# Attention on one core: order of maxima, values and scores within a slot of TensorE's program

## The chip, the cores and the metric

The kernel runs on one core of a Trainium2 chip. A core has TensorE (PE in the profile, its weight loads PEld), VectorE (DVE), ScalarE (ACT), GpSimd (POOL) and SyncE (SP, which here starts the transfers). The metric is the device time of one execution in microseconds (us), the median of three runs.

## The reference

Two blocks in a row; each is a layer normalisation, an attention-like part times a gate, and a residual. The change touches only the causal attention of the first block, for batch 8, 1024 positions, 16 heads of 16:

```python
q, k = _rope(q, k)
scores = jnp.einsum('bqhd,bkhd->bhqk', q, k) * scale
causal = jnp.triu(jnp.ones((S, S), dtype=bool), k=1)
scores = jnp.where(causal, -jnp.inf, scores)
attn = jax.nn.softmax(scores, axis=-1)
out = jnp.einsum('bhqk,bkhd->bqhd', attn, v).reshape(B, S, H * Dh)
```

Everything else (a soft mixture of experts, a linear attention with retrieval, a gated sparse layer) is the same in both kernels.

## The kernel before

`program` calls nine stages one after the other; `attend` is the second. It takes 32 steps, each with 4 heads of one batch element (2 pairs `r` of 2 heads `par`; the two heads of a pair use the upper and the lower half of TensorE's rows). All operands stay in on-chip memory; q, k and v of a step are loaded three steps ahead.

The softmax needs the row maximum before the exponential. It is found by a separate pass, a step or so earlier, and goes into the scores by the matmul itself: the negated maximum, split in three parts of 16 bits, is put as three further rows beside q, against rows of ones beside k. So a step has these pieces, and each has 18 units (`NU`), one for each **slot** of TensorE's program:

- **Scores** (S, `scores`, L615): the products of keys and queries of unit n, two heads, 128 x 1024, into one of two buffers `at_st`. They wait until the exponential of unit n-2 is done.
- **Exponential** (ScalarE, `exp`, L696): `at_pt` from `at_st`, one instruction a unit. On the blocks of the diagonal GpSimd then zeroes the masked half (L567).
- **Values** (V, `values`, L632): `at_pt` times v, added up in `at_o`, a single buffer of PSUM. They do not stand in every slot: `values_at` lists them for slots 5, 6, 8, 11, 12, 13, 15, 17, 19 and 20, where 18, 19, 20 are slots 0, 1, 2 of the step after.
- **Maxima** (M, `max_scores`, L591 and L598): the same products once more, with queries on the partitions, for a later step, into three buffers `at_sm`, which VectorE reduces (L731, L733), two reductions a unit. Unit m waits until the first reduction of unit m-1 is done (`sm_read`). In slot n it is unit 12+n of the next step for n below 6, and unit n-6 of the step after that from then on (`AHEAD` = 12).
- **The turn** (T, `turn_max`, L606), once in a step, in slot 10: eight transposes bring the finished maxima of the next step from the partitions to a row. They write into `at_o`, which is free only between the two halves of the values: after `copy_out(s, 0)` (ScalarE, L691, which takes the first half out), and before the values of slot 11 begin the second. ScalarE copies the turned rows to `at_nmt` (`copy_max`, L686), TensorE waits for that copy ahead of the values of slot 11 (`nm_copied`), and SyncE spreads the rows to q (`put_max`, L515).

Each engine has its own program, in a fixed order; they meet only at semaphores. ScalarE's order around the turn is what it must be read against:

```python
exp(s, n)
if n == 9:
    copy_out(s, 0)
if n == turn_at and ahead > 0:
    copy_max(s + 1)
```

So ScalarE does exponential 9, the copy of the first half, exponential 10, the copy of the turned maxima, exponential 11. The copy of the second half, `copy_out(s, 1)`, stands behind exponential 3 of the next step, and the values of slot 5 wait for it.

A step's program on TensorE begins at slot 3 (`lag`) and ends at slot 2 of the next. 28 steps stand in a hardware loop (`Fori`), four to an iteration, and the last four are written out.

Of the kernel before, what the change touches and what calls it, by code (L numbers as in the profile page):

```python
# [379 lines left out]
def max_products(kind, arg):  # L380

    if kind == "own":
        return [(i, P * i, P, P * x) for x, i in enumerate(arg)]
    if kind == "all":
        return [(arg, 0, 512, 0)]
    long, short = arg
    if long == 2:
        return [(2, 0, 256, 0), (6, 512, 256, 256)]
    if long == 3:
        return [(3, 0, 384, 0), (5, 512, 128, 384)]  # L390
    return [(7, 512, 384, 0), (1, 0, 128, 384)]
# [12 lines left out]
def attend(nc, qk_parts, v_c, eye_bf, eye_half, mask_q, o_t):  # L404
# [7 lines left out]

    UNITS, MAXU = exp_units(), max_units()
    QUADS = sorted({(q0 // 512, j) for unit in UNITS for _, j, q0, _, _ in unit})
    NQ = len(QUADS)
    NB, NP = 4, 9
# [6 lines left out]
    values_order = [q for n in sorted(values_at) for q in values_at[n]]  # L423
    FIRST = values_order.index((1, 0))
    freed = [max(values_order.index((q0 // 512, j)) for _, j, q0, _, _ in unit) + 1 for unit in UNITS]
    OWN = [n for n, unit in enumerate(UNITS) if any(q0 == P * j for _, j, q0, _, _ in unit)]
    own_blocks = [sum(q0 == P * j for _, j, q0, _, _ in unit) for unit in UNITS]
    NO = sum(own_blocks)
    lag = 3
    with Phase(nc, "at") as ph:  # L430
# [48 lines left out]
        def steps(eng, step):  # L479

            with eng.Fori(0, B - 1) as b:
                for g in range(NB):
                    step(b, b * NB + g, g, 2)
            for g in range(NB):
                step(B - 1, (B - 1) * NB + g, g, min(2, NB - 1 - g))
# [94 lines left out]
        @block.tensor  # L580
        def _(pe):
            pe.wait_ge(const_in, 3 * 16)
            pe.wait_ge(const_set, 5)

            def max_scores(s, u, m):
                kind, arg, r = MAXU[m]

                pe.wait_ge(*sm_read(s * 2 * NU + 2 * m - 1))
                for x, (i, k0, w, at) in enumerate(max_products(kind, arg)):
                    for par in range(2):  # L590
                        mm = pe.matmul(sm[(2 * m + par) % 3][:, at:at + w], qs[u][half(par, ROWS), r, i * P:i * P + P],  # L591
                                       ks[u][half(par, ROWS), r, k0:k0 + w], start=x == 0 or kind == "rest",
                                       stop=kind != "own", skip_group_check=True)
                if kind == "own":
                    for a in range(2):
                        for par in range(2):
                            bank = sm[(2 * m + par) % 3][:, :].rearrange("p (x n) -> p x n", n=P)
                            mm = pe.matmul(bank[:, :, 64 * a:], spread[half(par, 64), a], causal[half(par, 64), a, :, 64 * a:],  # L598
                                           start=False, stop=a == 1, skip_group_check=True)
                mm.then_inc(sm_done.sem, 1)  # L600

            def turn_max(s):
                pe.wait_ge(*nm_ready(s + 1))
                pe.wait_ge(*o_copied(s * 2 - 1))
                for i in range(TILES):
                    mm = pe.transpose(tr[0:NMAX * G, i * P:i * P + P], nm3[:, PLACE[i], :], ident[:, :])  # L606
                mm.then_inc(nm_turned.sem, 1)

            def scores(s, u, n):
                if n == 0:  # L610
                    pe.wait_ge(*nm_in(s + 1))
                pe.wait_ge(*exp_done(s * NU + n - 1))
                for r, j, q0, w, at in UNITS[n]:
                    for par in range(2):
                        mm = pe.matmul(st[n % 2][:, par, at:at + w], ks[u][half(par, 64), r, j * P:j * P + P],  # L615
                                       qs[u][half(par, 64), r, q0:q0 + w], start=True, stop=True, skip_group_check=True)
                mm.then_inc(st_done.sem, 1)

            def values(s, u, quad):
                c, j = quad  # L620
                ends = [where[c, j, r][0] for r in range(2)]
                if j == 0 and c == 0:
                    pe.wait_ge(*v_spread(s + 1))
                    pe.wait_ge(*o_copied(s * 2))
                if j == 0 and c == 1:
                    pe.wait_ge(*o_copied(s * 2 + 1))
                pe.wait_ge(*exp_done(s * NU + ends[1] + 1))
                if j >= 4 * c:
                    pe.wait_ge(*own_done(s * NO + sum(own_blocks[:ends[1] + 1])))
                for h in range(G):  # L630
                    n, q0, w, at = where[c, j, h // 2]
                    mm = pe.matmul(o[h * VP:h * VP + VP, q0 - 512 * c:q0 - 512 * c + w], vs[u][:, j, h],  # L632
                                   pt[n % NP][:, h % 2, at:at + w], start=j == 0,
                                   stop=quad == values_order[-1 if c else FIRST - 1], skip_group_check=True)
                mm.then_inc(pv_done.sem, 1)

            def slot(s, u, n, ahead, tail):

                scores(s, u, n)
                of, m = (1, AHEAD + n) if n < NU - AHEAD else (2, n - NU + AHEAD)  # L640
                to = (u + of) % NB
                if ahead >= of:
                    if of == 2 and m == 0:
                        pe.wait_ge(*loaded[to](tail(of)))
                    max_scores(s + of, to, m)

            def step(b, s, u, ahead):
                times = lambda of: (b if u + of < NB else b + 1) + 1
                for n in range(lag, NU):
                    slot(s, u, n, ahead, times)  # L650
                    if n == turn_at and ahead > 0:
                        turn_max(s + 1)
                    if n == turn_at + 1 and ahead > 0:
                        pe.wait_ge(*nm_copied(s + 2))
                    for quad in values_at.get(n, ()):
                        values(s, u, quad)
                for n in range(lag):
                    if ahead > 0:
                        slot(s + 1, (u + 1) % NB, n, ahead - 1, None)
                    for quad in values_at.get(NU + n, ()):  # L660
                        values(s, u, quad)

            pe.wait_ge(*loaded[0](1))
            for m in range(NU):
                max_scores(0, 0, m)
            pe.wait_ge(*loaded[1](1))
            for m in range(AHEAD):
                max_scores(1, 1, m)
                if m == 7:
                    turn_max(0)  # L670
            pe.wait_ge(*nm_copied(1))
            for n in range(lag):
                slot(0, 0, n, 2, None)
            steps(pe, step)

        @block.scalar
# [1701 lines left out]
```

## Time and profile before

| | us |
|---|---|
| median of three runs | 4970.26 |
| lowest and highest | 4951.91, 4983.78 |
| the profiled execution | 4958.4 |
| its span | 4956.8 |
| TensorE busy | 4289.4 (87%) |
| VectorE busy | 3147.1 (63%) |
| ScalarE busy | 1721.6 (35%) |
| attention, steady stretch | 403 to 1365, that is 962.0 |

The span is what the trace holds, from the first instruction to the last; the execution's time is 1.6 us longer. Shares are averages over all nine stages. The attention fills about a fifth of the span, and each of its 31 steps in the steady stretch takes some 31 us. Only what happens there bears on the change.

### The profile page before, as it was taken

The page shows a single profiled execution, that of the slowest core. Times are in us where ns is not written, and L with a number is a line of the kernel's source. Part 1 is how long each engine was busy: PE and PEld are TensorE (multiplying, and loading weights), DVE is VectorE, ACT ScalarE, POOL GpSimd, SP SyncE. Part 2 cuts the span into 40 slices and gives each one's busy share as a digit, 9 for nine tenths or more (in the row PEclk, how much of TensorE's full clock was granted, in tenths as well). Part 3 has the DMA queues.
Part 4 walks back from the last instruction along what each step waited for, and adds up shares of the span by engine and source line. Part 5 has one row for each costly group of instructions (what it writes and reads, how often), then busy time and mean ns, then how long its engine had stood idle before and what let it go on. Part 6 is the DMA issues. An engine that isn't in the chain of part 4 may idle for free. (4 is left out here: it accounts for less than half of the span.)

```text
span 4956.8 us, 84858 instructions
## 1 busy us (share of the span) xinstructions
PE 4289.4 (87%) x25520; PEld 2841.5 (57%) x25520; DVE 3147.1 (63%) x6264; ACT 1721.6 (35%) x2921; POOL 1318.5 (27%) x1350
## 2 busy tenths in 40 slices
PE   7758888888868888779989989988888888699998
PEld 3434444444435655569978868864444444377776
DVE  5657777777735344334434456657777777588887
ACT  4424666566643233345521134420000000133333
POOL 3431222222212131200000022222222222277776
PEclk9977999999988998889999989999999999899999
DMA  5673444444322222122257634442222222111111
GB/s 182 223 189 60 79 76 78 73 80 75 61 88 84 76 91 83 66 97 104 79 169 236 214 117 144 143 130 62 67 60 68 60 64 64 41 51 51 55 54 50
DMA packets 399756, 475.89 MB, mean 96 GB/s; under 512 B 92289, under 2 KB 302977, under 8 KB 398530
## 3 DMA queue, kind: packets, MB, share of 16 engines
q1 hardware_dynamic: 397378, 464.88, 33.2%
q0 software_dynamic: 2176, 8.39, 0.5%
q8 instruction: 118, 1.93, 0.2%
q14 instruction: 84, 0.69, 0.0%
HBM read 269.66 MB, written 201.88 MB: 95 GB/s over the span
## 5 line engine op out<-in xcount | busy, mean ns | idle before, releaser
L696 ACT ACTIVATE at_pt<-at_st 128x1024 f32<-128x1024 f32 x576 | 572.7, 1024 | 363.4 <-PE at_st L615 363.0
L733 DVE TENSOR_REDUCE at_parts<-at_sm 128x4 f32<-128x512 f32 x640 | 412.6, 687 | 140.7 <-PE at_sm L598 107.2
L591 PE MATMUL at_sm<-at_ks,at_qs 48*128 48x128 f32 (+3 forms) x2304 | 310.7, 351 | 166.3 <-DVE at_parts L731 75.6
L1843 POOL TENSOR_TENSOR rt_qx<-rt_qkT,rt_hm 128x1024 f32<-128x1024 f32 x128 | 241.2, 1906 | 670.1 <-PE rt_p_a L1866 609.3
L567 POOL TENSOR_SCALAR_AFFINE_SELECT at_pt<-at_pt 128x256 f32<-128x256 f32 x512 | 198.9, 406 | 827.6 <-ACT at_pt L696 824.4
L731 DVE TENSOR_REDUCE at_parts<-at_sm 128x1 f32<-128x512 f32 x512 | 330.0, 686 | 95.7 <-PE at_sm L591 95.5
L632 PE MATMUL at_o<-at_pt,at_vs 128*32 128x512 f32 (+3 forms) x3072 | 337.6, 528 | 18.9 <-ACT at_nmt L686 18.4
L591 PEld LDWEIGHTS at_sm<-at_ks,at_qs 48*128 48x128 f32 x2304 | 201.7, 206 | 258.8 <-DVE at_parts L731 114.9
L1874 PE MATMUL rt_p_r<-rt_st,rt_qkT 128*128 (+3 forms) x640 | 277.2, 531 | 68.2 <-DVE rt_acc L1984 65.7
L1984 DVE SCALAR_TENSOR_TENSOR rt_acc<-rt_p_r,rt_gt,rt_acc 128x128 f32<-128x128 f32 x896 | 304.6, 349 | 25.0
L887 POOL TENSOR_TENSOR di_lg<-di_lg,di_mb 128x1024 f32<-128x1024 f32 x64 | 166.0, 2633 | 544.1 <-ACT di_mb L990 544.1
L615 PEld LDWEIGHTS at_st<-at_qs,at_ks 64*128 64x128 f32 x1536 | 144.7, 194 | 281.1 <-ACT at_pt L696 144.4
L615 PE MATMUL at_st<-at_qs,at_ks 64*128 64x512 f32 (+3 forms) x1536 | 280.5, 403 | 17.4 <-issue 14.9
L1866 PE MATMUL rt_p_a<-rt_qx,rt_qkT 128*128 128x512 f32 x512 | 262.2, 602 | 2.9 <-DVE rt_asb L1961 2.9
L950 PE MATMUL di_sl<-di_xs,di_lg 128*128 128x257 f32 x1024 | 251.6, 401 | 12.2 <-ACT di_lg L995 12.2
L918 PE MATMUL di_pl<-di_sn_t,di_xt 128*128 128x512 f32 x512 | 246.7, 630 | 1.5 <-DMA di_xt<-s_xn_t 1.0
L1938 ACT ACTIVATE rt_onT<-rt_p_w 128x256 f32<-128x256 f32 x64 | 24.5, 383 | 624.6 <-PE rt_p_w L1922 624.6
L1324 PE MATMUL mx_pc<-mx_eos,mx_ect 128*128 (+1 forms) x1024 | 235.0, 382 | 0.0
L950 PEld LDWEIGHTS di_sl<-di_xs,di_lg 128*128 128x128 f32 x1024 | 201.2, 202 | 48.0 <-ACT di_lg L995 12.6
L2191 PE MATMUL sw_p_m<-sw_w1r,sw_xnr 128*128 128x512 f32 x768 | 200.2, 410 | 26.0 <-DVE sw_h L2270 25.9
L1874 PEld LDWEIGHTS rt_p_r<-rt_st,rt_qkT 128*128 128x128 f32 x640 | 100.0, 189 | 192.6 <-DVE rt_acc L1984 99.8
L2208 PE MATMUL sw_p_r<-sw_w2r,sw_hr 128*128 128x256 f32 x1536 | 202.8, 289 | 8.6 <-POOL sw_hr L2141 8.6
(233 smaller groups left out, 8734.7 us busy)
## 6 DMA issues: line engine op xcount, KB each, us to landing
s_qk_parts<-pr_part_t SPq DMA_DIRECT2D x64, 512.0 KB, 4.5
s_ec_t<-di_ect SPq DMA_DIRECT2D x64, 512.0 KB, 2.6
mx_ect<-s_ec_t SPq DMA_DIRECT2D x64, 512.0 KB, 3.6
at_qs<-s_qk_parts SPq DMA_DIRECT2D x192, 128.0 KB, 4.3
at_ks<-s_qk_parts SPq DMA_DIRECT2D x192, 128.0 KB, 6.2
s_o_t<-at_ot SPq DMA_DIRECT2D x64, 256.0 KB, 2.1
mx_ot<-s_o_t SPq DMA_DIRECT2D x64, 256.0 KB, 3.8
s_v<-pm_vp SPq DMA_DIRECT2D x64, 256.0 KB, 2.2
```

Source lines behind the costliest of these rows:

```text
L591: mm = pe.matmul(sm[(2 * m + par) % 3][:, at:at + w], qs[u][half(par, ROWS), r, i * P:i * P + P], ks[u][half(par, ROWS), r, k0:k0 + w], st ...
L615: mm = pe.matmul(st[n % 2][:, par, at:at + w], ks[u][half(par, 64), r, j * P:j * P + P], qs[u][half(par, 64), r, q0:q0 + w], start=True, s ...
L632: mm = pe.matmul(o[h * VP:h * VP + VP, q0 - 512 * c:q0 - 512 * c + w], vs[u][:, j, h], pt[n % NP][:, h % 2, at:at + w], start=j == 0, stop ...
L696: ac.activation(pt[n % NP][:, :, :], st[n % 2][:, :, :], ACT.Exp, scale=DH ** -0.5).then_inc(exp_done.sem, 1)
L731: ve.tensor_reduce(parts[:, h, at:at + 1], bank[:, :], AX.X, ALU.max).then_inc(sm_read.sem, 1)
L733: ve.tensor_reduce(parts[:, h, at:at + 3 * step_of + 1:step_of], bank[:, :].rearrange("p (x n) -> p x n", n=P), AX.X, ALU.max).then_inc(sm ...
L918: mm = pe.matmul(pl[n % 2][:, 4 * c2:4 * c2 + 4], xt[u][:, n, c], sn_t[:, c, c2 * 512:c2 * 512 + 512], start=c == 0, stop=c == 1)
L950: mm = pe.matmul(sl[:, m % 2, 0:D + 1], lg[u][:, n, m * P:m * P + P], xs[u][:, n], start=n == 0, stop=n == N - 1)
L1843: ins = gp.tensor_tensor(qx[:, i % 2, 8 * c:8 * c + 8], qkT[:, i % 4, c].unsqueeze(1).broadcast_to((P, 8, P)), hm[:, :].unsqueeze(2).broad ...
L1866: pe.matmul(p_a[m % 2][:, :, :], qkT[:, i % 4, 2 + m // 2], qx[:, i % 2, 4 * m:4 * m + 4], start=True, stop=True).then_inc(a_made.sem, 1)
L1874: pe.matmul(p_r[c][:, 0:n], qkT[:, i % 4, c], src, start=True, stop=True).then_inc(r_made.sem, 1)
L1984: ins = ve.scalar_tensor_tensor(out=acc[:, i % 2, c], in0=src, scalar=g, in1=acc[:, i % 2, c], op0=ALU.mult, op1=ALU.add)
```

## The change

In each slot the scores now come last. Before, a slot was scores, maxima, (turn), values. Now it is maxima, (turn), values, scores. The order of the units within each kind, all waits, the buffers and the programs of the other engines stay as they are.

```diff
-            def slot(s, u, n, ahead, tail):
-
-                scores(s, u, n)
+            def ahead_max(s, u, n, ahead, tail):
+
                 of, m = (1, AHEAD + n) if n < NU - AHEAD else (2, n - NU + AHEAD)
                 to = (u + of) % NB
                 if ahead >= of:
...
                 for n in range(lag, NU):
-                    slot(s, u, n, ahead, times)
+                    ahead_max(s, u, n, ahead, times)
                     if n == turn_at and ahead > 0:
                         turn_max(s + 1)
                     if n == turn_at + 1 and ahead > 0:
                         pe.wait_ge(*nm_copied(s + 2))
                     for quad in values_at.get(n, ()):
                         values(s, u, quad)
+                    scores(s, u, n)
                 for n in range(lag):
                     if ahead > 0:
-                        slot(s + 1, (u + 1) % NB, n, ahead - 1, None)
+                        ahead_max(s + 1, (u + 1) % NB, n, ahead - 1, None)
                     for quad in values_at.get(NU + n, ()):
                         values(s, u, quad)
+                    if ahead > 0:
+                        scores(s + 1, (u + 1) % NB, n)
```

The start, ahead of the first step, is turned in the same way.

TensorE's program at slot 10 of the first step, before. `at_st0` holds the scores of even slots, `at_st1` those of odd ones; L606 is the turn, REGISTER_ALU rows make the number that a wait compares with.

```order
L615 MATMUL at_st0<-at_qs0,at_ks0 128x512 x2
L588 REGISTER_ALU
L591 MATMUL at_sm2<-at_ks2,at_qs2 128x512
L591 MATMUL at_sm0<-at_ks2,at_qs2 128x512
L603 REGISTER_ALU
L604 REGISTER_ALU
L606 MATMUL at_o<-at_ident,at_nm3 12x128 x8
L612 REGISTER_ALU
L615 MATMUL at_st1<-at_qs0,at_ks0 128x512 x2
```

The scores of slot 10 (`at_st0`) come first, the turn is behind them, and the scores of slot 11 follow it. The same place now:

```order
L615 MATMUL at_st1<-at_qs0,at_ks0 128x512 x2
L588 REGISTER_ALU
L591 MATMUL at_sm2<-at_ks2,at_qs2 128x512
L591 MATMUL at_sm0<-at_ks2,at_qs2 128x512
L603 REGISTER_ALU
L604 REGISTER_ALU
L606 MATMUL at_o<-at_ident,at_nm3 12x128 x8
L612 REGISTER_ALU
L615 MATMUL at_st0<-at_qs0,at_ks0 128x512 x2
```

The turn stands behind the scores of slot 9 (`at_st1`), and those of slot 10 behind the turn. The kinds of rows are the same, and each scores row holds the unit before.

TensorE's program from there to the values of slot 11 (L632, the wait for the copy of the turned maxima is at the row ahead of them), before:

```order
L615 MATMUL at_st1<-at_qs0,at_ks0 128x512 x2
L588 REGISTER_ALU
L591 MATMUL at_sm1<-at_ks2,at_qs2 128x384
L591 MATMUL at_sm2<-at_ks2,at_qs2 128x384
L591 MATMUL at_sm1<-at_ks2,at_qs2 128x128
L591 MATMUL at_sm2<-at_ks2,at_qs2 128x128
L626 REGISTER_ALU
L632 MATMUL at_o<-at_pt5,at_vs0 32x512 x2
L632 MATMUL at_o<-at_pt6,at_vs0 32x512 x2
```

The scores of slot 11 are issued ahead of the wait. The same place now:

```order
L591 MATMUL at_sm1<-at_ks2,at_qs2 128x384
L591 MATMUL at_sm2<-at_ks2,at_qs2 128x384
L591 MATMUL at_sm1<-at_ks2,at_qs2 128x128
L591 MATMUL at_sm2<-at_ks2,at_qs2 128x128
L626 REGISTER_ALU
L632 MATMUL at_o<-at_pt5,at_vs0 32x512 x2
L632 MATMUL at_o<-at_pt6,at_vs0 32x512 x2
L612 REGISTER_ALU
L615 MATMUL at_st1<-at_qs0,at_ks0 128x512 x2
```

The scores of slot 11 (`at_st1`) are behind the wait and behind the values.

Third, the head of the hardware loop on TensorE (L481 is the branch), before and now:

```order
L591 MATMUL at_sm1<-at_ks1,at_qs1 128x128
L591 MATMUL at_sm2<-at_ks1,at_qs1 128x128
L481 UNCONDITIONAL_BRANCH
L481 ISA
L615 MATMUL at_st1<-at_qs0,at_ks0 128x384 x2
L615 MATMUL at_st1<-at_qs0,at_ks0 128x128 x2
L588 ISA
L591 MATMUL at_sm0<-at_ks1,at_qs1 128x512
L591 MATMUL at_sm1<-at_ks1,at_qs1 128x512
```

```order
L615 MATMUL at_st0<-at_qs0,at_ks0 128x384 x2
L615 MATMUL at_st0<-at_qs0,at_ks0 128x128 x2
L481 UNCONDITIONAL_BRANCH
L481 ISA
L591 MATMUL at_sm0<-at_ks1,at_qs1 128x512
L591 MATMUL at_sm1<-at_ks1,at_qs1 128x512
L612 ISA
L615 MATMUL at_st1<-at_qs0,at_ks0 128x384 x2
L615 MATMUL at_st1<-at_qs0,at_ks0 128x128 x2
```

Before, the first work behind the branch was the scores of slot 3. Now it is the maxima of slot 3, and the scores of slot 2 are issued ahead of it, behind the maxima of slot 2.

## Rows read from the trace of the kernel before

**Rows 1.** Waits over the attention stage: engine line waited for, us in total, times, longest.
```profile
PE at_sm L591 <- DVE at_parts L731: 66.1, 123, 0.8
...
PE at_sm L591 <- DVE at_parts L733: 49.4, 93, 0.6
...
PE at_o L632 <- ACT at_nmt L686: 17.7, 30, 0.7
PE at_st L615 <- issue: 14.9, 6, 2.8
...
PE at_o L606 <- ACT at_ot L691: 1.0, 1, 1.0
```

**Rows 2.** Timeline, slots 9 to 13 of one step: start us, us, engine, line.
```profile
800.67 0.50 PE L615 MATMUL at_st<-at_qs,at_ks 64*128 64x512 f32 x2
...
801.00 0.56 PE L591 MATMUL at_sm<-at_ks,at_qs 48*128 48x128 f32 x8
801.29 1.02 ACT L696 ACTIVATE at_pt<-at_st 128x1024 f32<-128x1024 f32 x1 [0.88 <-PE at_st L615]
...
801.80 0.40 PE L615 MATMUL at_st<-at_qs,at_ks 64*128 64x512 f32 x2
...
802.21 0.59 ACT L691 ACTIVATE at_ot<-at_o 128x512 f32<-128x512 f32 x1
802.68 1.03 ACT L696 ACTIVATE at_pt<-at_st 128x1024 f32<-128x1024 f32 x1
...
802.75 0.49 PE L591 MATMUL at_sm<-at_ks,at_qs 48*128 48x512 f32 x2 [0.56 <-DVE at_parts L733]
...
803.17 0.61 PE L606 MATMUL at_o<-at_ident,at_nm 128*12 128x128 bf16 x8
...
803.71 0.49 PE L615 MATMUL at_st<-at_qs,at_ks 64*128 64x512 f32 x2
803.90 1.01 ACT L686 ACTIVATE at_nmt<-at_o 12x1024 fp32r<-12x1024 bf16 x1 [0.19 <-PE at_o L606]
...
804.94 3.64 SPq L515 DMA_DIRECT2D at_qs<-at_nmt  x6
...
805.15 1.07 PE L632 MATMUL at_o<-at_pt,at_vs 128*32 128x512 f32 x8 [0.62 <-ACT at_nmt L686]
...
806.15 0.50 PE L615 MATMUL at_st<-at_qs,at_ks 64*128 64x512 f32 x2
...
807.82 0.50 PE L615 MATMUL at_st<-at_qs,at_ks 64*128 64x512 f32 x2
...
816.01 0.50 PE L615 MATMUL at_st<-at_qs,at_ks 64*128 64x512 f32 x2
```

**Rows 3.** Timeline of TensorE at a loop head.
```profile
789.24 0.51 PE L615 MATMUL at_st<-at_qs,at_ks 64*128 64x384 f32 x4 [2.53 <-issue]
```

**Rows 4.** Windows: the stage, three stretches at half clock; PEclk stands before the DMA share.
```profile
403.00:1365.00 962.00, 812.74 (x7298) 406.51 (x7296) 737.50 (x1250) 598.89 (x642) 206.83 (x519) 0.93 0.42 75
520.60:523.90 3.30, 3.30 (x16) 0.70 (x12) 0.97 (x2) 1.34 (x2) 0.00 (x0) 0.50 0.33 111
541.20:547.80 6.60, 5.84 (x30) 2.88 (x30) 4.61 (x11) 3.71 (x5) 2.09 (x5) 0.50 0.61 125
1298.80:1302.10 3.30, 3.30 (x20) 1.54 (x18) 2.36 (x7) 1.24 (x2) 1.02 (x3) 0.50 1.03 211
```

**Rows 5.** Timeline, slots 11 to 13 of a step whose clock fell at 520.5 us.
```profile
520.40 1.86 PE L632 MATMUL at_o<-at_pt,at_vs 128*32 128x512 f32 x8 [0.61 <-ACT at_nmt L686]
...
524.61 0.50 PE L615 MATMUL at_st<-at_qs,at_ks 64*128 64x512 f32 x2
```

**Rows 6.** Timeline, slots 2 to 5, around the copy of the second half.
```profile
820.80 0.51 PE L615 MATMUL at_st<-at_qs,at_ks 64*128 64x384 f32 x4
...
822.27 0.59 ACT L691 ACTIVATE at_ot<-at_o 128x512 f32<-128x512 f32 x1
...
824.11 1.78 PE L632 MATMUL at_o<-at_pt,at_vs 128*32 128x512 f32 x8
```

More of the change, by code:

```diff
@@ L672, in _ @@
             for n in range(lag):
-                slot(0, 0, n, 2, None)
+                ahead_max(0, 0, n, 2, None)
+                scores(0, 0, n)
             steps(pe, step)
```

## The prediction

> S, M and V are scores, maxima and values of a slot, T is the turn; S10 is the scores of slot 10, and so on.
>
> **What bounds the kernel now.** I read four views, in this order. First the waits inside the attention [rows 1]: TensorE is busy 812.7 of 962.0 us there [rows 4], and what it waits for is almost only VectorE: 66.1 + 49.4 us ahead of maxima, 0.8 us at most in one wait. The copy of the turned maxima costs it 17.7 us in 30 waits, the loop heads 14.9 us in 6, the copy of the first half one wait of 1.0 us. ScalarE, at two thirds of this stretch (598.9 us), is never what it waits for with scores. So TensorE's own order is the bound, in slots with values by its work (the slot from S12 to S13 takes 1.67 us, and nothing is idle in it), in slots without values together with VectorE.
>
> Then the timeline of one turn [rows 2]. The reader is to see that today nothing at the turn waits long: S10 is issued at 801.80, ahead of M10 and T, so exponential 10 (802.68) runs beside them, and ScalarE is free for the copy of the turned maxima 0.19 us after T. S11 goes out at 803.71, ahead of the wait for that copy, which takes 0.62 us.
>
> Third, a loop head, where TensorE stands still for 2.53 us for reasons of its own ("issue") [rows 3]. Fourth, the windows, for the granted clock [rows 4]: 0.93 on average, which is full speed (2.4 GHz) with stretches at half (1.2 GHz). In slices of 0.1 us I find the first 32 us of the stretch and 17 falls behind them; three are shown. They come behind places where TensorE was thinly used: behind each of the six loop heads, 4 times just behind T, and 7 times near slot 5, where two waits of 0.55 us for VectorE stand close together. Most last 3 to 7 us.
>
> **The change, part by part.** *The repeated order.* Before, the stream is S M V S M V; now it is M V S M V S. Between one M and the next there is one V and one S in both, so VectorE gets each unit of maxima when it did before, and what TensorE waits for it stays. The only thing that moves is which S stands where: each is one place later against M, V and T. S waits for the exponential two units back, as before. V is one slot nearer to the exponential that it needs, but `values_at` leaves three units at least between them (V13 needs unit 10, V15 unit 12, V17 unit 14), and S has waited for that one by then; GpSimd's masking of the diagonal comes behind M and so beside it. Cost 0; it is hidden by the slot in between.
>
> *The turn* is the place where the order matters, because ScalarE's order is unchanged: exponential 9, copy of the first half, exponential 10, copy of the turned maxima. I walk it with the durations of [rows 2], from the end of V8 (800.67 before, call it 0). S8 takes 0.33 (800.67 to 801.00), so M9 starts at 0.33. It takes 0.80 and S9 starts at 1.13. Exponential 9 starts 0.62 behind it (800.67 to 801.29), at 1.75. The copy of the first half starts 0.92 later (801.29 to 802.21), at 2.67, and takes 0.59: 3.26. T must wait for it, and with 0.2 for the release (804.91 to 805.15 is 0.24) it starts at 3.46. Before, T started at 803.17 - 800.67 = 2.50: **0.96 us** more. T takes 0.54, S10 starts at 4.00, M11 at 4.34. Exponential 10 starts at 4.62, the copy of the turned maxima 0.95 behind it, at 5.57, and ends at 6.58. V11 starts at 6.82. Before, it was 805.15 - 800.67 = 4.48. So V11, and all behind it, is **2.34 us** later, of which TensorE stands still for 0.96 us ahead of T and 2.1 us ahead of V11 instead of 0.6. Nothing hides this: VectorE's next unit, M12, is behind V11 and S11, and so is exponential 11. It happens in 31 steps: **+72 us**.
>
> *Queues behind that.* SyncE issues the six transfers of `put_max` as soon as the copy is there (804.94, 3.64 us long) and the first to need them is the S0 of the next step at 816.01 [rows 2]; both move by the same 2.3 us, so their slack of 7 us stays. 0 us.
>
> *The copy of the second half* stands behind exponential 3, and V5 waits for it. S2 and S3 take the places of 820.80 and 821.43 [rows 6]. Exponential 2 starts at 821.42, exponential 3 at 822.35, the copy at 823.3, and it is done at 823.9; V5 started at 824.11. A tie: 0, at most 0.2 us a step (6 us).
>
> *Loop head.* M3 is now the first work behind the branch, 0.33 us earlier than behind S3: six times, -2 us. The last step ends with exponential 17 one values group (1.0 us) later: +1 us. Together -1.
>
> *Clock.* This is the term that the trace of before shows only from its neighbours. Now TensorE stands still at the turn three times within some 5 us (0.55 ahead of M10, then 0.96, then 2.1). The nearest row is the loop head, where one gap of 2.2 to 2.8 us was followed by a fall six times of six [rows 3, 4]; the turn as it is, with 0.55 and 0.62, had 4 in 31. I take it that all 31 fall. One fall behind the turn costs this: from V11 to S13 it is 807.82 - 805.15 = 2.67 us at full clock [rows 2] and 524.61 - 520.40 = 4.21 at half [rows 5]: 1.54. 27 more falls at 1.54: **+42 us**. The ends are 0, if none is added, and 31 x 3.1 = 96 us, if each lasts twice as long, as it did behind most loop heads (the second window at 541 us is 6.6 us long). I choose 42, as slots 11 to 13 are dense, and a fall behind T today lasted 3.3 us (520.6 to 523.9).
>
> The Trainium skill, "TensorE: Matmul & The Clock Gate", section "A second HAM failure mode: psum-queue depth-cycling", says that many small pauses between groups of matmuls can make the clock go back and forth, so that throughput is lost though each matmul looks normal. By that rule every turn would fall even without a long gap, and the number of falls would be 31 of 31 before too, with no clock term left for the change (the time of the first rival); the trace shows 4 in 31, so it is the long gap that I price.
>
> **Sum.** 72 - 1 + 42 = +113 us on 4958.4 us, the profiled execution's time; that execution is 12 us below the median, so the median comes to 4970.3 + 113 = **5083 us**, 2.3% slower.
>
> **Rivals.**
>
> *The stall without the clock.* The gaps are split by T, S10 and M11, and the loop head's gap may have more to it. Then it is +71: 5041 us. For it: the turn with its pauses of 0.6 us rarely falls. Against: the gap ahead of V11 is now as long as a loop head's.
>
> *The clock stays low for longer.* At half clock the exponentials' scores come later too, and a fall that begins inside the gap has its stretch extended. +71 + 93 = 5134 us.
>
> *Faster: maxima first feeds VectorE sooner.* If M no longer stands behind an S of 0.33 us when VectorE's bank comes free, TensorE's 216 waits for it (123 + 93, [rows 1]) are shorter for the chain VectorE to M to VectorE: at most 0.33 us each, 71 us, and 4899 us if the turn costs nothing. It decides where S, not VectorE, is the last thing ahead of M. Against: in the rows of each of these waits S was long issued (M10 waited 0.56 us with S10 done), and one S still stands between two M.
>
> *It does not do what it says*, or about nothing: the delay at the turn is caught up, because TensorE waits for VectorE less in slots 14 to 17. There VectorE would have to be ahead, and its buffers `at_sm` allow one unit. Within 1%: 4990 us.
>
> **Chances and range.** Stall with clock as priced 0.52; without clock 0.20; clock lower for longer 0.15; nothing to be measured 0.08; faster 0.05. Within the first, 5060 to 5110. The range from 5025 to 5140 takes in the first three with the 6 us of V5 and the 16 us by which the runs shown lie apart, and leaves out 0.13. About 1% is what a measurement of this kernel can tell from no change. Slower by over 1% (above 5020) 0.87, within 1% 0.10, faster 0.03: the two last cases, and the low end of the second.
>
> **What the profile after would show.** A wait of TensorE for the copy of the turned maxima (L632 for L686) of about 2.1 us, 30 times or so, some 63 us in place of 17.7. A new wait of the turn for the copy of the first half (L606 for L691), about 1 us each, 30 us in all. Waits of maxima for VectorE about as before (115 us). The step 34 to 35 us long instead of 31, and the granted clock in the stage down from 0.93 to about 0.89, with a fall behind each turn. The other eight stages unchanged. The prediction is wrong if the copy of the turned maxima starts ahead of exponential 10 in ScalarE's order, if T is not held by the copy of the first half, or if the falls do not come.

## The result, and the profile after

The changed kernel takes 5089.07 us (median of 4 runs, 5073.44 to 5106.25), the kernel before 4974.83 us (4 runs). The ratio is 1.0238, with a 95% interval from 1.0189 to 1.0286: slower by 114 us. The forecast was 5083 us.

The profiled execution took 5106.25 us, 17 above its median. In its trace the attention, from the first scores to the last copy of a result, runs from 405.1 to 1531.2 us; before, it ran from 403.1 to 1395.1. That is 134 us more, and the stages behind it, which the change does not touch, took 3573 us for 3562 (in the eight kernels of the experiments they take 3553 to 3565, so 12 us of this kind mean nothing).

Waits of TensorE inside the attention of the changed kernel (line waited for, us in total, times, longest), which answer to [rows 1]:

```profile
PE at_sm L591 <- DVE at_parts L734: 65.3, 121, 0.6
PE at_o L632 <- ACT at_nmt L689: 57.6, 30, 2.0
PE at_sm L591 <- DVE at_parts L736: 49.2, 92, 0.9
PE at_o L606 <- ACT at_ot L694: 18.9, 30, 0.8
PE at_sm L591 <- issue: 17.6, 6, 3.4
```

L734 and L736 are the reductions (before L731 and L733), L689 and L694 the copies of the turned maxima and of the first half (before L686 and L691). The waits for VectorE are what they were, 65.3 and 49.2 against 66.1 and 49.4 us. The two waits of the turn are new or have grown: 57.6 us in 30 waits for 17.7, and 18.9 in 30 for 1.0. The "issue" of the loop heads now stands ahead of maxima, 17.6 us in six waits for 14.9; over all ten traces one such wait lasts from 2.0 to 4.1 us, so these 3 us cannot be told from chance. The values wait for the copy of the second half once, for 0.9 us in the last step, and scores never wait for SyncE's transfers.

One turn of the changed kernel, slots 8 to 13, as in [rows 2] (start us, us, engine, line; L699 is the exponential):

```profile
816.65 0.50 PE L615 MATMUL at_st<-at_qs,at_ks 64*128 64x512 f32 x2
...
817.19 2.13 ACT L699 ACTIVATE at_pt<-at_st 128x1024 f32<-128x1024 f32 x2 [1.01 <-PE at_st L615]
...
817.78 0.40 PE L615 MATMUL at_st<-at_qs,at_ks 64*128 64x512 f32 x2
...
819.22 0.59 ACT L694 ACTIVATE at_ot<-at_o 128x512 f32<-128x512 f32 x1
...
819.86 0.61 PE L606 MATMUL at_o<-at_ident,at_nm 128*12 128x128 bf16 x8 [0.63 <-ACT at_ot L694]
...
820.40 0.50 PE L615 MATMUL at_st<-at_qs,at_ks 64*128 64x512 f32 x2
...
820.95 1.02 ACT L699 ACTIVATE at_pt<-at_st 128x1024 f32<-128x1024 f32 x1 [1.14 <-PE at_st L615]
...
821.87 1.00 ACT L689 ACTIVATE at_nmt<-at_o 12x1024 fp32r<-12x1024 bf16 x1
...
823.10 1.93 PE L632 MATMUL at_o<-at_pt,at_vs 128*32 128x512 f32 x8 [1.95 <-ACT at_nmt L689]
...
824.96 0.79 PE L615 MATMUL at_st<-at_qs,at_ks 64*128 64x512 f32 x2
...
827.98 0.79 PE L615 MATMUL at_st<-at_qs,at_ks 64*128 64x512 f32 x2
...
830.03 0.50 PE L615 MATMUL at_st<-at_qs,at_ks 64*128 64x512 f32 x2
```

Read it from 816.65, the end of V8. S9 goes out at 817.78. Exponential 9 is the second half of the ScalarE row at 817.19, the copy of the first half follows at 819.22, and T, which has to wait for it 0.63 us, starts at 819.86: 3.21 us behind V8 where it was 2.50. S10 comes behind T, at 820.40, exponential 10 at 820.95, and only then the copy of the turned maxima, at 821.87. V11 waits 1.95 us for it and starts at 823.10, 6.45 us behind V8 where it was 4.48. The two numbers that the reader should compare are 6.45 and 4.48: **1.97 us** of stall a step. The rows behind V11 tell of the clock: V11, S11, M12 and V12 take 4.88 us (823.10 to 827.98), where four like pieces (V11, S12, M12, V12) took 2.67 at full clock in [rows 2].

The granted clock (it stands ahead of the DMA share), over the stage and behind this turn:

```profile
403.00:1480.00 1077.00, 867.29 (x7190) 412.26 (x7190) 731.55 (x1234) 594.27 (x630) 202.75 (x509) 0.85 0.38 66
822.20:828.80 6.60, 5.70 (x26) 1.66 (x26) 1.57 (x3) 1.69 (x2) 0.00 (x0) 0.50 0.56 113
```

0.85 where [rows 4] had 0.93, and half speed (1.2 GHz, 0.50) from 822.2 to 828.8. Over the attention the changed kernel runs at half speed in 36 stretches, 290 us in all behind the first one; before, 17 stretches and 106 us. Nearly every turn has one: 29 of the 36 begin between the start of T and V11, and 27 of these last 6.8 us (before, 4 of the 17 begin at a turn, behind V11, and last 3.4).

How much of a step is stall and how much clock is seen in the distance from one turn to the next. Two turns of the kernel before, with no fall between them (29.42 us):

```profile
489.00 0.61 PE L606 MATMUL at_o<-at_ident,at_nm 128*12 128x128 bf16 x8
...
518.42 0.61 PE L606 MATMUL at_o<-at_ident,at_nm 128*12 128x128 bf16 x8
```

And two of the changed kernel (34.00 us, the median of its 30 distances is 34.05), with the fall that each of its steps has:

```profile
495.73 0.61 PE L606 MATMUL at_o<-at_ident,at_nm 128*12 128x128 bf16 x8 [0.63 <-ACT at_ot L694]
...
529.73 0.61 PE L606 MATMUL at_o<-at_ident,at_nm 128*12 128x128 bf16 x8 [0.63 <-ACT at_ot L694]
```

### The profile page after: what moved, and what is told of

The parts are those of the page before. It is cut to its first block and busy times, and to the rows that moved or that the text cites. A ratio compares the mean times of both kernels' runs of the same rounds, so it can differ in the third digit from the quotient of the medians.

```text
span 5104.7 us, 84859 instructions
## 1 busy us (share of the span) xinstructions
PE 4369.6 (86%) x25520; PEld 2855.7 (56%) x25520; DVE 3147.3 (62%) x6264; ACT 1728.4 (34%) x2921; POOL 1318.7 (26%) x1350
## 5 line engine op out<-in xcount | busy, mean ns | idle before, releaser
L699 ACT ACTIVATE at_pt<-at_st 128x1024 f32<-128x1024 f32 x576 | 576.5, 1024 | 500.6 <-PE at_st L615 496.9
L736 DVE TENSOR_REDUCE at_parts<-at_sm 128x4 f32<-128x512 f32 x640 | 412.5, 686 | 190.1 <-PE at_sm L598 104.0
L632 PE MATMUL at_o<-at_pt,at_vs 128*32 128x512 f32 (+3 forms) x3072 | 381.5, 589 | 63.3 <-ACT at_nmt L689 59.6
L734 DVE TENSOR_REDUCE at_parts<-at_sm 128x1 f32<-128x512 f32 x512 | 329.9, 686 | 171.0 <-PE at_sm L591 170.7
L591 PEld LDWEIGHTS at_sm<-at_ks,at_qs 48*128 48x128 f32 x2304 | 213.0, 213 | 283.2 <-DVE at_parts L734 122.7
L615 PE MATMUL at_st<-at_qs,at_ks 64*128 64x512 f32 (+3 forms) x1536 | 293.6, 420 | 2.6 <-ACT at_pt L699 2.5
```

Of the source, the lines that this page charges most:

```text
L699: ac.activation(pt[n % NP][:, :, :], st[n % 2][:, :, :], ACT.Exp, scale=DH ** -0.5).then_inc(exp_done.sem, 1)
L734: ve.tensor_reduce(parts[:, h, at:at + 1], bank[:, :], AX.X, ALU.max).then_inc(sm_read.sem, 1)
L736: ve.tensor_reduce(parts[:, h, at:at + 3 * step_of + 1:step_of], bank[:, :].rearrange("p (x n) -> p x n", n=P), AX.X, ALU.max).then_inc(sm ...
```

## The experiments

The first four ran on one chip beside 20 runs of the kernel before (median 4968.92 us), the other four beside 14 (4968.62 us). Distances from turn to turn in steps without a fall are quoted as "clean step"; before has 29.4 us.

**e1, the turn in the old order.** TensorE's order is the new one, but slots 8 to 11 keep that of before.

```diff
                 for n in range(lag, NU):
+                    if 8 <= n <= 11:
+                        scores(s, u, n)
                     ahead_max(s, u, n, ahead, times)
...
-                    scores(s, u, n)
+                    if not (8 <= n <= 11):
+                        scores(s, u, n)
```

> The changed kernel, but slots 8 to 11 keep the order of before (scores, maxima, turn, values); the other fourteen slots have the new order. Theory A (the loss arises at the turn alone, from ScalarE's order there, and from the clock that falls behind it): the turn is issued as before, V11 starts 4.5 us behind V8, the waits for the copy of the turned maxima are back at about 18 us, and the time is that of before, 4975 us within 15. Theory B (each scores group that comes later in its slot costs a little in every slot, the turn being only one of 18): 14 of 18 slots are still in the new order, so about 14/18 of the 114 us stay, 5060 us. Theory C (the new order makes TensorE's use thinner everywhere and the clock falls more often): granted clock in the stage near the 0.85 of the changed kernel, time above 5040 us.

Measured: 4969.59 us, ratio to before 0.9995 (0.9968 to 1.0022). Clean step 29.34 us. TensorE's waits at the turn, from 440 to 1365 us:

```profile
PE at_o L632 <- ACT at_nmt L692: 18.2, 30, 0.7
...
PE at_st L615 <- ACT at_pt L702: 15.5, 30, 0.7
PE at_o L606 <- ACT at_ot L697: 1.1, 1, 1.1
```

18.2 and 1.1 us are the numbers of before. The wait of scores for an exponential, 0.5 us once a step, is that of S8, which in this kernel follows directly behind S7; it lies in time in which M8 would have waited for VectorE, as the clean step shows. Fourteen slots in the new order cost nothing that can be measured: theory B, a little in each slot, is out. So is C: the granted clock is 0.95 in this stretch.

**e2, the turn alone in the new order.** The kernel of before, with slots 9, 10 and 11 in the new order.

```diff
                 for n in range(lag, NU):
-                    slot(s, u, n, ahead, times)
+                    if not 9 <= n <= 11:
+                        scores(s, u, n)
+                    ahead_max(s, u, n, ahead, times)
...
                     for quad in values_at.get(n, ()):
                         values(s, u, quad)
+                    if 9 <= n <= 11:
+                        scores(s, u, n)
```

> The kernel of before, but slots 9, 10 and 11 have the new order (maxima, turn, values, scores). Theory A: T waits for the copy of the first half and V11 for the copy behind exponential 10 as in the changed kernel, V11 some 2 us later than before, S12 with it, and a fall of the clock at nearly each turn: 5070 to 5095 us. Theory B: 3 of 18 slots, 3/18 of 114 us: 4994 us. Theory C: near before, under 5000 us.

Measured: 5081.8 us, ratio 1.0235 (1.0196 to 1.0275): the whole loss of the change, from three of eighteen slots. The two waits of the turn are those of the changed kernel, 1.9 and 0.6 us each (from 440 to 1365 us, which holds 26 turns):

```profile
PE at_o L632 <- ACT at_nmt L691: 49.6, 26, 2.0
...
PE at_o L606 <- ACT at_ot L696: 15.8, 26, 0.6
```

**e3, ScalarE's order.** The changed kernel with TensorE's program untouched; ScalarE does both copies ahead of the exponential that they stood behind.

```diff
                 for n in range(lag + 1, NU):
-                    exp(s, n)
                     if n == 9:
                         copy_out(s, 0)
                     if n == turn_at and ahead > 0:
                         copy_max(s + 1)
+                    exp(s, n)
```

> The changed kernel, TensorE's order untouched, but ScalarE does the copy of the first half ahead of exponential 9 and the copy of the turned maxima ahead of exponential 10. Theory A: T need not wait for exponential 9 nor the turned maxima for exponential 10; walked with the rows of before, T starts 2.5 us and V11 4.5 us behind V8, both as before: 4975 us within 15, the granted clock in the stage near 0.93. Theory B and C: TensorE's order is what costs, so it stays at 5060 to 5090 us.

Measured: 4969.5 us, ratio 1.0001 (0.998 to 1.0022). Clean step 29.47 us. One of its turns (L694 and L689 are the two copies, L699 the exponentials):

```profile
486.34 0.59 ACT L694 ACTIVATE at_ot<-at_o 128x512 f32<-128x512 f32 x1
486.82 1.03 ACT L699 ACTIVATE at_pt<-at_st 128x1024 f32<-128x1024 f32 x1
...
487.40 0.61 PE L606 MATMUL at_o<-at_ident,at_nm 128*12 128x128 bf16 x8
...
487.95 0.51 PE L615 MATMUL at_st<-at_qs,at_ks 64*128 64x512 f32 x2
488.13 1.01 ACT L689 ACTIVATE at_nmt<-at_o 12x1024 fp32r<-12x1024 bf16 x1 [0.29 <-PE at_o L606]
...
489.06 1.00 ACT L699 ACTIVATE at_pt<-at_st 128x1024 f32<-128x1024 f32 x1
...
489.38 1.66 PE L632 MATMUL at_o<-at_pt,at_vs 128*32 128x512 f32 x8 [0.61 <-ACT at_nmt L689]
```

The copy of the first half is over at 486.93, ahead of T; the copy of the turned maxima starts 0.73 us behind T's start and exponential 10 comes after it; V11 waits 0.61 us, as in [rows 2]. The granted clock from 440 to 1365 us is 0.91, under the 0.93 that I gave; this execution ran 10 us above the median, and only four of its falls begin at a turn, as before. The new order of TensorE is harmless as soon as nothing that TensorE waits for stands behind an exponential whose scores it has not issued yet. This is the cause, shown from the other engine.

**e4, the stall filled.** The changed kernel; the products of S11 are issued five times more ahead of the wait in slot 11, into the buffer that S11 overwrites afterwards. They are extra work, and the output stays the same.

```diff
+            def fill(s, u, n, times):
+                pe.wait_ge(*exp_done(s * NU + n - 1))
+                for _ in range(times):
+                    for r, j, q0, w, at in UNITS[n]:
+                        for par in range(2):
+                            pe.matmul(st[n % 2][:, par, at:at + w], ks[u][half(par, 64), r, j * P:j * P + P],
+                                      qs[u][half(par, 64), r, q0:q0 + w], start=True, stop=True, skip_group_check=True)
...
                     if n == turn_at + 1 and ahead > 0:
+                        fill(s, u, n, 5)
                         pe.wait_ge(*nm_copied(s + 2))
```

> The changed kernel with the products of S11 issued five times more, without any use, ahead of the wait for the copy of the turned maxima in slot 11 (into the buffer that S11 writes anyway; 5 x 0.33 = 1.7 us of work in a wait of 2.0). The dependencies and the stall stay, the idleness goes. Theory A, which splits the loss into 62 us of stall and some 50 us of clock: the falls behind the turn go, the granted clock in the stage is back at 0.92 or more, and the time is 5035 us, from 5025 to 5050. If the loss is the stall alone and the clock costs nothing: the time of the changed kernel, 5089 us. If it is the clock alone: 4975 us.

Measured: 5008.97 us, ratio 1.0095 (1.0065 to 1.0125). TensorE's rows from one turn to the next (L624 is the fill, L640 the values):

```profile
455.11 0.61 PE L606 MATMUL at_o<-at_ident,at_nm 128*12 128x128 bf16 x8 [0.63 <-ACT at_ot L703]
...
486.53 0.61 PE L606 MATMUL at_o<-at_ident,at_nm 128*12 128x128 bf16 x8 [0.63 <-ACT at_ot L703]
...
487.65 1.37 PE L624 MATMUL at_st<-at_qs,at_ks 64*128 64x512 f32 x10
489.77 1.07 PE L640 MATMUL at_o<-at_pt,at_vs 128*32 128x512 f32 x8 [0.75 <-ACT at_nmt L698]
```

From T to V11 it is 3.24 us (486.53 to 489.77), to the hundredth what it is in the changed kernel (819.86 to 823.10): the chain of waits is untouched. The turns lie 31.42 us apart, and the granted clock is that of before. The windows from 440 to 1365 us, of e4, of the changed kernel and of the kernel before, in this order:

```profile
440.00:1365.00 925.00, 770.28 (x6988) 391.57 (x6990) 680.44 (x1147) 552.67 (x587) 189.15 (x475) 0.95 0.42 74
```

```profile
440.00:1365.00 925.00, 741.98 (x6208) 352.33 (x6206) 628.55 (x1061) 511.51 (x543) 175.81 (x442) 0.86 0.39 69
```

```profile
440.00:1365.00 925.00, 779.19 (x7104) 389.56 (x7100) 714.88 (x1211) 581.34 (x624) 201.61 (x507) 0.94 0.42 75
```

Only three falls of e4 begin at a turn, for 29 in the changed kernel. So a clean step is 31.45 us: 2.05 more than before is the stall, 64 us in 31 steps. The rest of the changed kernel's 34.0 us, 2.55 a step or 79 us in all, is the clock, and 5089 - 5009 = 80 us says the same. My expectation missed the total by 16 us at its near end (5025 to 5050). The stall alone, 64 us above before, would be 5033, and the median is 24 us below that. The two traces are 46 us apart and show where most of the gap lies. 9 us are in the stages behind the attention (3553 us for 3562). Some 6 are in the first stretch at half speed, which ends at 417 us in e4 and at 435 in the kernel before. Behind it both are at half speed for about as long, 109 and 106 us. So the traces do not show that the fill also spares e4 the falls that the kernel before has elsewhere, and the rest of the 24 us stays open.

**e5 and e6, one copy at a time.** The edit of e3 for the copy of the first half alone (e5) and for the copy of the turned maxima alone (e6).

> The changed kernel with one half of ScalarE's order altered: the copy of the first half goes ahead of exponential 9, the copy of the turned maxima stays behind exponential 10. Theory A: the wait ahead of T goes, the one ahead of V11 stays near 2 us; V11 is walked to 5.8 us behind V8 against 4.5 before, 1.3 us or 40 us in all, and most turns still see the clock fall: 5035 to 5065 us. A rival in which the wait ahead of T is what matters: under 5000 us.

> The other half alone: the copy of the turned maxima goes ahead of exponential 10, the copy of the first half stays behind exponential 9. Theory A: T still waits 0.6 us, V11 waits 0.6 as before; V11 5.1 us behind V8, 0.6 us late, 19 us in all, and few falls at the turn are added: 4985 to 5005 us. The rival in which the wait ahead of T is what matters: 5040 us or more.

Measured: e5 5061.54 us, ratio 1.0184 (1.0145 to 1.0223); e6 5011.42 us, ratio 1.008 (1.0057 to 1.0103), 6 us above what I had given. Waits at the turn of e5:

```profile
PE at_o L632 <- ACT at_nmt L689: 48.8, 26, 1.9
```

and of e6:

```profile
PE at_o L606 <- ACT at_ot L694: 17.4, 28, 0.6
PE at_o L632 <- ACT at_nmt L689: 14.7, 28, 0.7
```

The two act apart from each other, as in the walk: e5 loses the wait ahead of T and keeps 1.9 us ahead of V11, which starts 5.75 us behind V8 (5.8 walked); e6 keeps the wait ahead of T and has V11 at 5.19 (5.1 walked), with a clean step of 30.15 us, 0.75 above before. What e6 missed is the clock: I had given few added falls at the turn, and 16 of its turns have one, for 4 before. Its granted clock, from 440 to 1365 us:

```profile
440.00:1365.00 925.00, 767.61 (x6700) 375.54 (x6696) 678.97 (x1145) 553.03 (x587) 189.70 (x474) 0.90 0.42 74
```

Of the two, the copy of the turned maxima behind exponential 10 is the dear one: with it out of the way 78 of the 114 us are gone, with the other alone 28.

**e7 and e8, the opposite direction.** If the turn's chain is what TensorE waits for, then an earlier turn should beat the kernel before. e7 is the kernel before with the turn in slot 9:

```diff
-    turn_at, values_at = 10, {5: [(0, 0)], 6: [(0, 1)], 8: [(0, 3), (0, 2)], 11: [(1, 0)], 12: [(1, 1)], 13: [(1, 2)],
+    turn_at, values_at = 9, {5: [(0, 0)], 6: [(0, 1)], 8: [(0, 3), (0, 2)], 11: [(1, 0)], 12: [(1, 1)], 13: [(1, 2)],
...
-                    if n == turn_at + 1 and ahead > 0:
+                    if n == 11 and ahead > 0:
                         pe.wait_ge(*nm_copied(s + 2))
...
                     exp(s, n)
-                    if n == 9:
+                    if n == 8:
                         copy_out(s, 0)
```

> A better kernel, if the reading is right: the kernel of before, with the turn in slot 9 instead of 10 and ScalarE's copy of the first half behind exponential 8 instead of 9; TensorE's wait for the turned maxima stays in slot 11. V8 is done when S9 begins, so the copy of the first half is ready for T behind M9, the copy of the turned maxima starts behind exponential 9, and V11 need not wait: walked, V11 starts 3.7 us behind V8 against 4.5, 0.75 us in 31 steps, 23 us, and the four falls of the clock at the turn go: 4940 us. If the 17 us of wait for the turned maxima only turn into wait for VectorE: 4969 us.

Measured: 4931.74 us, ratio 0.9925 (0.9897 to 0.9953). TensorE's waits from 440 to 1365 us, and two of its turns, 28.68 us apart:

```profile
PE at_sm L591 <- DVE at_parts L731: 78.4, 146, 0.6
PE at_sm L591 <- DVE at_parts L733: 31.8, 59, 0.6
...
PE at_o L606 <- ACT at_ot L691: 1.0, 1, 1.0
PE at_o L632 <- ACT at_nmt L686: 0.4, 1, 0.4
```

```profile
477.77 0.61 PE L606 MATMUL at_o<-at_ident,at_nm 128*12 128x128 bf16 x8
...
506.45 0.61 PE L606 MATMUL at_o<-at_ident,at_nm 128*12 128x128 bf16 x8
```

The wait for the turned maxima is gone (0.4 us), and 0.7 of a clean step with it: 22 us of the 37 gained. The other 15 are not explained by its trace, which lies 19 us under that of before: the four falls at the turn are gone, as expected, but others last longer, and behind the first stretch it is at half speed for 116 us, for 106 before.

e8 adds one more set of useless products in slots 4 and 5:

```diff
-                for r, j, q0, w, at in UNITS[n]:
+                for r, j, q0, w, at in UNITS[n] * (2 if n in (4, 5) else 1):
                     for par in range(2):
                         mm = pe.matmul(st[n % 2][:, par, at:at + w], ks[u][half(par, 64), r, j * P:j * P + P],
```

> The same, and in slots 4 and 5 the products of the scores are issued twice (of no use, into the same buffer), in place of half of the 0.55 us that TensorE waits there for VectorE. No dependency moves. If the clock falls near slot 5 because TensorE is thinly used there, they go, at 1.5 to 3 us for each of about 7: 4925 us. If they come from elsewhere, as turn9, or a few us slower: 4940 to 4945 us.

Measured: 4914.11 us, ratio 0.9891 (0.9854 to 0.9927): the fastest version, 54.5 us under the kernel before, by their medians. Its clean step is 28.71 us, that of e7; what differs is the clock. The granted clock of e7 and then of e8, from 440 to 1340 us:

```profile
440.00:1340.00 900.00, 770.21 (x7008) 383.23 (x7008) 707.08 (x1200) 574.22 (x618) 199.44 (x498) 0.94 0.44 77
```

```profile
440.00:1340.00 900.00, 782.25 (x7406) 392.37 (x7402) 708.17 (x1202) 599.88 (x645) 205.85 (x517) 0.97 0.44 78
```

Behind the first stretch e8 is at half speed for 48 us, e7 for 116. Of e8's seven falls six come once in each iteration of the hardware loop, at its head, where TensorE stands still in every kernel here. That the falls near slot 5 are gone is as expected, though e7 has only three of them, and not seven as before; besides, three of e7's falls at loop heads last over 20 us, and none of e8's over 10.2. The ratios' intervals of e7 and e8 overlap (0.9897 to 0.9953, 0.9854 to 0.9927), but the slowest of e8's four runs, 4919.13 us, is faster than the fastest of e7's seven, 4920.66. Both beat the kernel before, by about 1%.

## Why the prediction was right, and where its sizes were off

The direction, the place and the mechanism hold; the total of +113 us, for 114 measured, owes something to luck: two errors cancel, a stall 8 us too large and a clock term at least 8 us too small.

*The repeated order costs nothing.* Right: e1 has fourteen slots of it and is at 0.9995.

*The walk through the turn.* Right in each of its steps' order, 0.4 us too long in the sum. It gave T at 3.46 and V11 at 6.82 behind V8; they are at 3.21 and 6.45. ScalarE takes up exponential 10 in 0.55 us, not 0.62, and T starts 0.05 us behind the end of the copy (819.81 to 819.86), not 0.2. The 0.95 us from exponential 10 to the copy of the turned maxima stands in no row; it is 0.92 (820.95 to 821.87). So the **stall term of +72 us was over-sized**: 2.05 us in a clean step, 64 us.

*The clock.* The fall at each turn came. The step that failed is the size of one: I took 1.54 us, from a fall that lasted 3.3 us and began with V11 [rows 5], since slots 11 to 13 are dense. The stall has its own share in each: the falls begin ahead of V11 (at 822.0 against 823.10) and last 6.8 us, and each costs 2.55 us, not 1.54. That is 79 us, or some 73 beyond the four turns that fell before, at 1.54 each. With the stall it makes 137 us, and the attention of the two traces differs by 134. The medians differ by 114 only (one of the two profiled executions ran above its median, the other below) and leave 50 for the clock. Between 50 and 73 these runs do not decide. I had **+42 us**, too little by either count. The second rival had the falls' length about right, but not the price (3.1 us for each, 5134 us; its sum takes 93 us where 31 x 3.1 is 96), as a part of each fall lies in the stall, where TensorE had nothing to do anyway.

*The copy of the second half, the loop head, SyncE's transfers.* Priced at 0, -1 and 0 us. The trace has one wait for the copy of the second half, of 0.9 us, and none for the transfers, and the loop heads vary by more than their term; e1, which has the new order at slot 5 and at the loop head, bears out their sum and nothing finer.

*What the profile was to show.* The wait ahead of V11: 63 us forecast, 57.6. The wait ahead of T: 30 us forecast, 18.9, as 0.63 us each. The waits for VectorE unchanged: yes. Clock 0.89: it is 0.85, for the reason above. The step 34 to 35 us: 34.0.

*The rivals.* Maxima ahead of scores did not feed VectorE sooner; the waits for it changed by less than 2 us. That the delay is caught up in later slots is out too: a clean step of e4 keeps 2.05 us of it. "The stall without the clock", given 5041 us, is what e4 shows, at 5009.

The prediction set a rule of the Trainium skill, that many small pauses can make the clock go back and forth ("TensorE: Matmul & The Clock Gate", "A second HAM failure mode: psum-queue depth-cycling"), against one long pause. The traces show both. The long one: with the stall filled, three falls at the turn are left of 29. The small ones: in e6 no wait at the turn is longer than 0.7 us, one of 0.63 being added to the two of before, and falls at the turn go from 4 to 16. So by these traces the rule holds in this kernel, though not at every turn, and the long pause is not needed for a fall, as I had taken it to be.

## What to carry to other kernels

When a group of instructions moves within one engine's order, write down the other engines' orders around each wait and look for a copy that stands behind work which the move delays: here two copies on ScalarE behind two exponentials made up the whole loss, and moving either engine's order repaired it. Price a new stall of 2 us on TensorE at more than its length, because the clock that falls behind it cost as much again (2.55 us beside 2.05). Where TensorE has to wait anyway, a few useless matmuls of the same kind in the wait can be worth more than they cost.

## What the runs showed of the hardware that was not expected

Waits of 0.55, 0.63 and 1.95 us within the 6.45 us from V8 to V11, none as long as a loop head's, went before a fall to half speed in nearly every step, and the clock stayed there for 6.8 us, most of it slots in which TensorE had hardly a gap. Five useless pairs of products of 512 columns, 1.4 us in all, kept it up: 80 us of 5089. Short waits do it too, less often: with 0.55, 0.63 and 0.70 us around the turn (e6) 16 turns had a fall, with 0.55 and 0.62 (the kernel before) 4.

On ScalarE, what stands ready behind an exponential starts 0.92 us after the exponential's start, though that lasts 1.02 us in the trace (820.95 to 821.87 above, and 801.29 to 802.21 in [rows 2]). A walk through its queue that adds up the lasting times comes out 0.1 us too long for each.
